# A transposed copy of the context by DMA, a fold in four pieces, and late row norms on GpSimd

## The diff under test

The host also passes the context with features on partitions and rows along the free axis, in four blocks of 512 KB, one for each group. They are loaded straight to `ctx_t`, and the transposes on TensorE and their copies go. On the DMA queue Wv and Wih now stand ahead of the context, and each half of the context is followed by its two transposed blocks. The fold of Wv into the GRU's input weights is four pieces (two of 512 and two of 256 columns), each copied out on its own, and they stand at other places in the three programs. The norms of the second half of the rows are computed on GpSimd as a power of -0.5. Declarations and semaphore counts are left out here.

```diff
-def perceiver_layer(nc, x, ctx, attn_w, gru_w, w1, w2, b1, cols, rows, b2, out):
+def perceiver_layer(nc, x, ctx, ctx_turned, attn_w, gru_w, w1, w2, b1, cols, rows, b2, out):
...
-        ctx_t = sb("ctx_t", [P, HALVES, C, B, M // HALVES])
+        ctx_t = sb("ctx_t", [P, GROUPS, C, B, GT * P])
...
+        root = sb("root", [P, HT, B])
...
-        combined = ((bank[4], slice(0, 512)), (bank[5][:, 0:G * P - 512], slice(512, G * P)))
+        fold_ps = [bank[4], bank[5][:, 0:G * P - 512], bank[6], bank[5][:, G * P - 512:2 * (G * P - 512)]]
+        fold_columns = [slice(0, 512), slice(512, G * P)]
 
...
         def _(sp):
             sp.dma_start(xs[:, :], x[:, :]).then_inc(x_in, 16)
 
-            def load_context(h):
+            sp.dma_start(aw[:, 2, :, :], attn_w[:, 2, :, :]).then_inc(wv_in, 16)
+            sp.dma_start(gw[:, 0, :, :], gru_w[:, 0, :, :]).then_inc(wih_in, 16)
+            for h in range(HALVES):
                 part = slice(h * HT, (h + 1) * HT)
                 for b in range(B):
                     src = ctx[b].rearrange("(p t) d -> p t d", t=MT)
                     sp.dma_start(ctx_n[:, b, part, 0:D], src[:, part, :]).then_inc(ctx_in[h][b], 16)
-
-            load_context(0)
-            load_context(1)
-            sp.dma_start(aw[:, 2, :, :], attn_w[:, 2, :, :]).then_inc(wv_in, 16)
-            sp.dma_start(gw[:, 0, :, :], gru_w[:, 0, :, :]).then_inc(wih_in, 16)
+                for g in range(h * GROUPS // HALVES, (h + 1) * GROUPS // HALVES):
+                    sp.dma_start(ctx_t[:, g, :, :, :], ctx_turned[g]).then_inc(ctx_t_in[g], 16)
             sp.dma_start(gw[:, 1, :, :], gru_w[:, 1, :, :]).then_inc(whh_in, 16)
             sp.dma_start(rowv[:, :], rows.to_broadcast([P, NROWS])).then_inc(rows_in, 16)
             sp.dma_start(b2s[:, :], b2[:, :]).then_inc(b2_in, 16)
...
-                pool.wait_ge(r_ready, h + 1)
-                pool.wait_ge(pair_t, (h + 1) * PAIRS // HALVES)
+            pool.memset(root[:, :, :], -0.5).then_inc(pool_step, 1)
+            pool.wait_ge(pool_step, 7)
+
+            def scale_context(h):
                 for t in range(h * HT, (h + 1) * HT):
                     for b in range(B):
                         pool.tensor_scalar(context_tile(b, t), context_tile(b, t), r_ctx[:, t, b:b + 1], 1.0,
                                            ALU.mult, ALU.mult).then_inc(ctx_scaled, 1)
+
+            pool.wait_ge(r_ready, 1)
+            scale_context(0)
+            late = slice(HT, MT)
+            pool.wait_ge(ctx_sq, HALVES * B)
+            pool.wait_ge(ctx_sq_vec, HALVES * B)
+            pool.tensor_scalar(rms_ctx[:, late, :], ms[:, late, :], 1.0 / D, RMS_EPS, ALU.mult, ALU.add)\
+                .then_inc(mean_ready, 1)
+            pool.wait_ge(mean_ready, 1)
+            pool.tensor_tensor(r_ctx[:, late, :], rms_ctx[:, late, :], root[:, :, :], ALU.pow).then_inc(r_late_ready, 1)
+            pool.wait_ge(r_late_ready, 1)
+            scale_context(1)
 
...
 
-            def context_scale(h):
-                half = slice(h * HT, (h + 1) * HT)
-                act.wait_ge(ctx_sq, (h + 1) * B)
-                act.wait_ge(ctx_sq_vec, (h + 1) * B)
-                act.activation(rms_ctx[:, half, :], ms[:, half, :], ACT.Sqrt, scale=1.0 / D, bias=eps[:, 0:1])\
+            def context_scale():
+                act.wait_ge(ctx_sq, B)
+                act.wait_ge(ctx_sq_vec, B)
+                act.activation(rms_ctx[:, 0:HT, :], ms[:, 0:HT, :], ACT.Sqrt, scale=1.0 / D, bias=eps[:, 0:1])\
                    .then_inc(ctx_rms, 1)
 
-            def copy_pair(j):
-                act.wait_ge(pair_t, j + 1)
-                act.activation(pair_columns(j), pair_source(j), ACT.Copy).then_inc(pair_act, 1)
+            def copy_fold(n):
+                act.wait_ge(w_vi_done, n + 1)
+                act.activation(w_vi[:, n // 2, fold_columns[n % 2]], fold_ps[n], ACT.Copy,
+                               scale=colv[:, W_IN + n // 2:W_IN + n // 2 + 1]).then_inc(w_vi_act, 1)
 
...
             act.wait_ge(cols_in, 16)
             act.activation(w_qk[:, 1, :], w_qk_ps[1], ACT.Copy, scale=colv[:, W_SLOT + 1:W_SLOT + 2])\
                .then_inc(w_qk_act, 1)
-            copy_pair(0)
+            copy_fold(0)
             context_squares(0, 1)
-            context_scale(0)
-            copy_pair(2)
+            context_scale()
 
             def slots_rms(turn):
                 act.wait_ge(ssq_ready, turn + 1)
@@ -587,20 +576,14 @@
                     act.activation(nn[:, c, :], nn[:, c, :], ACT.Tanh,
                                    bias=colv[:, B_IH + 2 * C + c:B_IH + 2 * C + c + 1]).then_inc(n_ready, 1)
 
+            slots_rms(0)
+            softmax(0, 0)
             context_squares(1, 0)
-            slots_rms(0)
             context_squares(1, 1)
-            context_scale(1)
-            copy_pair(4)
-            softmax(0, 0)
-            copy_pair(6)
             softmax(0, 1)
-            act.wait_ge(w_vi_done, 1)
-            for src, cols_of in combined:
-                last = act.activation(w_vi[:, 0, cols_of], src, ACT.Copy, scale=colv[:, W_IN:W_IN + 1])
-            last.then_inc(w_vi_act, 1)
             softmax(0, 2)
             softmax(0, 3)
+            copy_fold(3)
             gates(0)
             slots_rms(1)
             with act.Fori(1, TURNS - 1) as turn:
...
-            def turn_pair(j):
-                h, b, t = pair_tiles(j)
-                pe.wait_ge(ctx_in[h][b], 16)
-                if j >= 4:
-                    before = [1, 3, 4, 5][j - 4]
-                    pe.wait_ge(pair_vec if before % 2 else pair_act, before // 2 + 1)
-                for c in range(C):
-                    for k in range(2):
-                        o = (2 * c + k) * P
-                        last = pe.transpose(bank[pair_banks[j]][:, o:o + P], ctx_n[:, b, t + k, c * P:(c + 1) * P],
-                                            ident[:, :])
-                last.then_inc(pair_t, 1)
-
-            def combine(i):
-                for dst, cols_of in combined:
-                    for c in range(C):
-                        last = pe.matmul(dst, aw[:, 2, c, i * P:(i + 1) * P], gw[:, 0, c, cols_of],
-                                         start=(c == 0), stop=(c == C - 1))
+            def fold(n):
+                i, cols_of = n // 2, fold_columns[n % 2]
+                for c in range(C):
+                    last = pe.matmul(fold_ps[n], aw[:, 2, c, i * P:(i + 1) * P], gw[:, 0, c, cols_of],
+                                     start=(c == 0), stop=(c == C - 1), skip_group_check=True)
                 last.then_inc(w_vi_done, 1)
 
...
-                h, columns = score_columns(g)
                 for c in range(C):
                     if g == 0:
                         pe.wait_ge(q_ready, turn * C + (c + 1))
                     for b in range(B):
                         last = pe.matmul(s_rows(g)[b * K:(b + 1) * K, :], q_t[:, c, b * K:(b + 1) * K],
-                                         ctx_t[:, h, c, b, columns], start=(c == 0), stop=(c == C - 1),
+                                         ctx_t[:, g, c, b, :], start=(c == 0), stop=(c == C - 1),
                                          skip_group_check=True)
                 last.then_inc(s_rows_ready, 1)
...
@@ -773,47 +742,43 @@
                         last = input_gate(2 * C + i, xn_ps[i], c, start=(i == 1 and c == 0))
                     last.then_inc(xn_done, 1)
 
-            turn_pair(0)
-            turn_pair(1)
-            turn_pair(2)
+            pe.wait_ge(wv_in, 16)
+            pe.wait_ge(wih_in, 16)
+            fold(0)
             pe.wait_ge(w_qk_act, 1)
             pe.wait_ge(w_qk_vec, 1)
             query(0)
             slot_squares(0)
-            turn_pair(3)
-            turn_pair(4)
-            pe.wait_ge(pair_act, 2)
+            pe.wait_ge(ctx_t_in[0], 16)
             score(0, 0)
-            pe.wait_ge(pair_vec, 2)
+            pe.wait_ge(ctx_t_in[1], 16)
             score(0, 1)
-            turn_pair(5)
             turn_scores(0, 0)
-            turn_pair(6)
+            fold(1)
             turn_scores(0, 1)
-            turn_pair(7)
-            pe.wait_ge(pair_act, 4)
-            pe.wait_ge(pair_vec, 4)
+            fold(2)
+            pe.wait_ge(ctx_t_in[2], 16)
             score(0, 2)
-            pe.wait_ge(wv_in, 16)
-            pe.wait_ge(wih_in, 16)
-            combine(0)
-            turn_scores(0, 2)
             pe.wait_ge(ctx_scaled, B * GT)
             update(0, 0)
+            turn_scores(0, 2)
+            pe.wait_ge(w_vi_vec, 1)
+            fold(3)
+            pe.wait_ge(ctx_t_in[3], 16)
             score(0, 3)
-            pe.wait_ge(w_vi_act, 1)
-            combine(1)
-            turn_scores(0, 3)
             pe.wait_ge(ctx_scaled, 2 * B * GT)
             update(0, 1)
+            turn_scores(0, 3)
             pe.wait_ge(ctx_scaled, 3 * B * GT)
             update(0, 2)
-            pe.wait_ge(w_vi_vec, 1)
```

(74 more changed lines are left out.)

## What the kernel has to compute

```python
slots = layernorm(x)
Pn = rmsnorm(ctx, input_norm_w);  k = Pn @ Wk.T;  v = Pn @ Wv.T
for _ in range(3):                                   # turns
    q = rmsnorm(slots, slot_norm_w) @ Wq.T
    a = softmax(einsum("bkd,bmd->bkm", q, k) / 16, over the 64 slots k)
    a = a / (a.sum(over m) + 1e-6)
    u = a @ v
    slots = gru_cell(u, slots, wih, whh, bih, bhh)
x = x + slots
x = x + head_mixing(layernorm(x))                    # 16 x 16 softmax of sin^2
x = x + layernorm(moe(layernorm(x))) * gamma + beta  # 8 experts, top 2, 256 -> 1024 -> 256
```

## The kernel as it stood

| | us |
|---|---|
| median of 3 runs (lowest to highest) | 138.69 (138.07 to 139.83) |
| the profiled execution: its time / span of its trace | 139.6 / 137.9 |
| TensorE (PE) busy | 120.9 (88%) |
| VectorE (DVE) busy | 69.2 (50%) |
| ScalarE (ACT) busy | 58.8 (43%) |
| GpSimd (POOL) busy | 25.7 (19%) |
| chain that ended last: PE / ACT / DVE / DMA / issue | 51% / 16% / 12% / 9% / 9% |

### Profiler output for the unedited kernel

The page is one execution under the profiler, slowest core; times in us unless marked ns, Lnnn a source line. Parts: engine busy times, 40 slices in busy tenths (PEclk is TensorE's granted clock), DMA queues, the critical chain, the costliest instruction groups (busy, mean ns, idle before and its releaser), DMA issues.

```text
span 137.9 us, 2832 instructions
## 1 busy us (share of the span) xinstructions
PE 120.9 (88%) x1015; PEld 80.0 (58%) x1015; DVE 69.2 (50%) x254; ACT 58.8 (43%) x180; POOL 25.7 (19%) x63
## 2 busy tenths in 40 slices
PE   4989679999969989699899799877999999999680
PEld 4977435568865439584459677662454635445540
DVE  0499860454374964747954854688643021040013
ACT  4086961540455970846923767301150500303040
POOL 6006899100000000000000000135376002020000
PEclk9999977999999999999999999999999999999999
DMA  3999999999999999200000070000599965307001
GB/s 81 327 347 409 415 428 414 421 416 423 418 423 411 423 430 416 102 0 0 0 0 0 17 214 0 0 0 20 122 327 427 423 281 164 152 0 276 36 0 38
DMA packets 7132, 30.33 MB, mean 220 GB/s; under 512 B 840, under 2 KB 3152, under 8 KB 4304
## 3 DMA queue, kind: packets, MB, share of 16 engines
q1 hardware_dynamic: 5584, 22.03, 40.8%
q0 software_dynamic: 1248, 7.60, 15.1%
q10 hardware_dynamic: 288, 0.54, 1.0%
HBM read 30.04 MB, written 0.13 MB: 219 GB/s over the span
## 4 chain that ended last, share of the span: by engine, by line
PE 51%; ACT 16%; DVE 12%; DMA 9%; issue 9%; POOL 1%; SPq 1%; DVEq 0%; POOLq 0%; ACTq 0%
ACT attn L571 10%; PE scores_ps L919 9%; PE gates_ps L946 5%; PE gates_ps L687 5%; DMA ctx_area<-in_ctx 5%; PE gates_ps L694 4%; PE scores_ps L720 4%; DMA gw_area<-in_w,w_row 4%; PE bank L736 4%; PE gates_ps L756 3%; PE bank L702 2%; PE bank L756 2%; PE bank L694 2%; ACT rh_nn L587 2%; PE scores_ps L932 1%
## 5 line engine op out<-in xcount | busy, mean ns | idle before, releaser
L571 ACT ACTIVATE attn<-scores_ps,neg_max,r_ctx 128x64 f32<-128x64 f32 x48 | 18.7, 419 | 6.0 <-DVE neg_max L1070 6.0
L919 PE MATMUL scores_ps<-w1w,aw 128*32 128x512 f32 (+1 forms) x96 | 15.6, 596 | 0.7 <-ACT aw L638 0.5
L946 PE MATMUL gates_ps<-w1w,attn 128*32 128x256 f32 (+1 forms) x192 | 15.2, 379 | 0.0
L736 PE MATMUL bank<-ctx_area,attn 128*64 128x257 f32 x96 | 13.6, 396 | 0.8 <-DVE attn L1078 0.5
L496 POOL TENSOR_TENSOR ctx_t<-euler,ctx_t 128x8 f32<-128x8 f32 x1 | 1.7, 1676 | 64.5 <-DVE ctx_t L1240 64.5
L720 PE MATMUL scores_ps<-ctx_t,aw 128*64 128x256 f32 x96 | 12.5, 391 | 1.4 <-ACT ctx_t L543 1.4
L1311 DVE TENSOR_TENSOR gw_area<-scores_ps,ctx_t 128x512 f32<-128x512 f32 x8 | 5.4, 690 | 14.7 <-PE scores_ps L919 13.6
L946 PEld LDWEIGHTS gates_ps<-w1w,attn 128*32 128x32 f32 x192 | 8.1, 110 | 5.6 <-issue 1.8
L571 ACT ACTIVATION_READ_ACCUMULATOR attn<-scores_ps,neg_max,r_ctx 128x1 f32 x48 | 10.5, 219 | 0.0
L850 PE MATMUL scores_ps<-ident,ones 128*128 128x128 f32 x76 | 10.1, 281 | 0.0
L459 POOL TENSOR_SCALAR ctx_area<-ctx_area,r_ctx 128x256 f32<-128x256 f32 x16 | 8.4, 542 | 8.7 <-PE gates_ps L680 8.7
(11 more groups left out here) (227 smaller groups left out, 238.0 us busy)
## 6 DMA issues: line engine op xcount, KB each, us to landing
w1w<-in_w SPq DMA_DIRECT2D x16, 1024.0 KB, 25.8
ctx_area<-in_ctx SPq DMA_DIRECT2D x4, 512.0 KB, 7.5
gw_area<-in_gru_w SPq DMA_DIRECT2D x2, 768.0 KB, 9.8
ctx_t<-in_b SPq DMA_DIRECT2D x6, 128.0 KB, 2.8
aw<-in_attn_w ACTq DMA_DIRECT2D x1, 512.0 KB, 4.2
rowv<-in_rows SPq DMA_DIRECT2D x1, 260.0 KB, 10.4
aw<-in_attn_w SPq DMA_DIRECT2D x1, 256.0 KB, 8.6
xs<-in_x SPq DMA_DIRECT2D x1, 128.0 KB, 3.8
```

The costliest lines, as they stand in the source:

```text
L571: last = act.activation(attn[:, t, b, :], s_turned(g)[:, t - g * GT, b, :], ACT.Exp, bias=neg_max[:, t, b:b + 1], scale=r_ctx[:, t, b:b + ...
L736: last = pe.matmul(u_ps[b * K:(b + 1) * K, :], attn[:, t, b, :], ctx_n[:, b, t, :], start=(t == 0), stop=(t == MT - 1), skip_group_check=True)
L919: last = pe.matmul(h_ps[n][l * CAP:(l + 1) * CAP, :], xg[:, c, o:o + CAP], weights(q, l, False, slice(c * FF + n * 512, c * FF + (n + 1) * ...
L946: last = pe.matmul(y_ps[q % 2][l * CAP:(l + 1) * CAP, :], h_t[:, f * P + l * CAP:f * P + (l + 1) * CAP], weights(q, l, True, slice(f * D, ...
```

## Measured

Change in run time: -2.6%.

| | before | after |
|---|---|---|
| median, us (lowest to highest) | 138.81 (138.07 to 139.83), 4 runs | 135.22 (135.01 to 135.47), 4 runs |
| ratio after / before, 95% interval | | 0.9739 (0.9693 to 0.9786) |
| the profiled execution / its span, us | 139.6 / 137.9 | 135.47 / 133.5 |
| busy PE / DVE / ACT / POOL, us | 120.9 / 69.2 / 58.8 / 25.7 | 116.5 / 66.8 / 56.4 / 26.6 |
| second turn's query starts, us | 39.03 | 35.07 |

The change takes 3.6 us. The profiled execution of before was 0.8 us above its median, and that of after 0.25 us above its own, so the two traces show somewhat more (4.4 us of span) than the medians do. Of that, 3.96 us lie in the first turn.

A forecast was written before the change was run, and what follows sets the result against it. The prediction took TensorE's program in the first turn as the limit: last transposes 4.5 us earlier, tail unchanged at 10.66 us, so 138.7 - 4.5 = 134.2. It predicted 134.3 us, range 132.3 to 137.0, faster by over 2% at 0.74.

The forecast's parts named there:

- fourth transposes: First turn, TensorE: the last transposes were to begin at about 23.8 us, 4.5 us before the old 28.37.
- predicted chain: First turn, TensorE: fold halves of 4.34 and 2.85 us stand before transposes the next exponentials wait for, so ScalarE idles.
- third maximum: First turn: after ScalarE's late squares to 19.2 us and GpSimd's power and mean, it was to come at 21.1 us.
- the tail: First turn, from the last transposes to the second turn's query: taken as it is, 10.66 us.
- The sum: First turn: from scores near 12.5 us through exponentials and third maximum to the last transposes at about 23.8 us.
- first exponentials: First turn, ScalarE: they were to follow the scores at about 15.9 us and last 1.6 us (four of 0.4).
- landing time: DMA ahead of the first scores: rates summed slice by slice put 3,216 KB, through the first transposed block, at 11.9 us.
- 4.5 us: First turn: last transposes earlier by this much than 28.37 us, and the turn's end moved by the same.
- The powers: Late norms on GpSimd, first turn: the power was priced at 1.7 us, by the old trace's one power, before the third maximum.
- The way to no gain: First turn: TensorE's clock falls while context streams at 232 to 302 GB/s; fourth block near 23 us, time 138.5; within 2% 0.21.

## Looking back

### Why the prediction was right, and which term was off

**The main cause: the fold of Wv stood on TensorE ahead of the third and fourth transposes of the scores, and now it stands in waits.** The predicted chain was: the fold's two halves (4.34 and 2.85 us) delay the transposes that the exponentials wait for. That held. With the change in place and only the fold put back there, and with TensorE kept busy by extra matmuls so that the clock of the profiled execution stayed at 1.00, the kernel took 138.99 us. The kernel before took 138.73 us beside it, and the changed kernel 135.22 us in the first series, in which the kernel before took 138.81: all of the gain goes. In the trace of that run the turn ends 3.5 us after the changed kernel's, and 2.8 us of that stand already at the fourth transposes (26.64 against 23.84 us). Most of it is the second half's doing: the third maximum came only 0.6 us later, because in the changed kernel it waits for GpSimd's power anyway.

**The fold's move and the transposed load count together.** The prediction spoke of both in one sentence, as if each brought a share. The shares don't add up so. The fold moved alone, with the context still transposed on TensorE and the norms by root and reciprocal, gained 1.0 us (137.72, against 138.72 of the kernel before in the same series). From that run's first query to its fourth transposes TensorE was busy 12.73 us of 13.96, and two pieces, 1.98 and 1.13 us, went into the tail of the turn, which took 13.58 us instead of 10.66. The load together with the powers, with the fold in its old place, gained nothing (138.75). Adding 32 transposes of a constant to the changed kernel cost 1.6 us (136.84). So neither part alone is worth more than 1 us in the orders tried; together they are worth 3.6.

**The sum was right up to the fourth transposes.** Scores were forecast from 12.5 us and started at 12.55; first exponentials 15.9, measured 16.22; third maximum 21.1, measured 21.54; fourth transposes 23.8, measured 23.84. The last agreement is in part luck: the third maximum was 0.44 us late, and the stretch from there to the fourth transposes took 2.30 us where 2.7 had been allowed. Summing the rates of the old trace over the new order of loads gave a usable landing time: TensorE's weight loads (PEld) for the scores waited for the first two blocks until 12.52 and 13.69 us. The one power of the old trace (1.68 us) priced the new one (1.68 us).

```profile
12.52 0.66 PEld L689 LDWEIGHTS scores_ps<-ctx_t,aw 128*64 128x64 f32 x8 [0.25 <-DMA ctx_t<-in_ctx_turned]
13.69 0.63 PEld L689 LDWEIGHTS scores_ps<-ctx_t,aw 128*64 128x64 f32 x8 [0.50 <-DMA ctx_t<-in_ctx_turned]
```

**The term that was off is the tail,** taken as 10.66 us from the fourth transposes to the second query. It measured 35.07 - 23.84 = 11.23 us. In the new order VectorE takes the fourth maximum ahead of the third division, and TensorE idles 1.32 us ahead of the third update; before, the second and third updates ran back to back behind the late transposes, as this row of the old trace shows:

```profile
28.69 1.96 PE L736 MATMUL bank<-ctx_area,attn 128*64 128x257 f32 x16
```

That is 0.6 us, read from the two traces and not tried by a run, and it makes the trace's 4.5 us into 4.0. The other 0.4 us between trace and medians lies in the executions that were profiled: that of before was 0.8 us above its median, that of after 0.25 us. So 135.2 came instead of 134.3.

**The powers were priced as a cost and are a part of the gain.** The prediction counted their 1.7 us on the path, which is right, but did not ask what would stand there without them. With the late norms by root and reciprocal again, ahead of the first exponentials, the kernel took 138.37 us: the late half lands at 15.7 and 17.2 us, the root waits for it and its squares, and the exponentials' table loads only behind the root, so the first exponential starts at 20.49 instead of 16.22 us. The power needs no table of ScalarE, and lets two groups of exponentials pass ahead of the late norms. This loss and that of the fold put back overlap: each alone takes most of the 3.6 us, so the gain needs both the fold and the root out of the way. A root behind those two groups was not tried. The Trainium skill, "ScalarE: Activation LUTs", section "What ACT_TABLE_LOAD costs", gives 1283 ns for the load and another 1380 ns for a drain. The load agrees (1.28 us); the drain doesn't show here, since the root ended at 19.17 us, the load began at 19.19 and the exponential at 20.49, so the switch cost 1.32 us in all.

**The way to no gain** was a fallen clock together with a slow stream of context. The stream did not slow (292 GB/s at the lowest slice after 3.75 us). In the changed kernel's profiled execution the clock stayed at 1.00 while the context was awaited, and the first piece of the fold stands in that wait. With the fold put back and nothing in its place, TensorE idled 3.12 us, the granted clock was 0.56 from 12 to 14 us, and the first scores took 3.54 us instead of 2.22; with extra matmuls there instead the clock was 1.00 again. The Trainium skill, "TensorE: Matmul & The Clock Gate", section "HAM oscillation — how this bites in real kernels", tells of the same: waits for loads between bursts of matmuls bring the clock down. The piece alone does not assure it: with the late norms back on ScalarE it was in its place, and the granted clock was still 0.50 from 14 to 16 us. Nor was a fallen clock dear here: the kernel with the fold put back took 138.75 us with it and 138.99 us with the clock held. In the kernel before, with extra matmuls in its waits, the fold's first half took 2.85 instead of 4.34 us, and the kernel 138.20 instead of 138.72 us.

Still open: whether a better order of the pieces, with the transposes left on TensorE, would gain more than 1.0 us; one order was tried, and without the powers. Nor was the order of the loads tried by itself.

### What to carry to other kernels

Work that nothing needs soon, standing in an engine's fixed order ahead of work that everything needs, can cost up to its full length, less what another wait covers; look for it between an operation and the wait that it ends. Before it is moved, count the room: a move into an engine that is full mostly shifts the delay, and what makes the room may look worthless when tried alone. When late data feed an operation that needs another table of ScalarE, a slower operation on an idle engine can be the better one, because it takes the wait and the table's load out of ScalarE's order.

### What was not expected of the hardware

- A power on GpSimd takes 1.68 us for 128 x 8 elements, against 0.20 us for a multiply-add of the same shape.
- The fold's first piece has a second use: it helps to hold the clock over the wait for context. With the fold put back and nothing in that wait, the granted clock was 0.56 and the first scores ran 1.3 us longer.
- Extra matmuls that keep the clock up in the kernel before were worth 0.5 us, although the half of the fold behind them became 1.5 us shorter in the trace.
